# A fused recurrence and mixture-of-experts layer: earlier tile tables and first weights, three weight buffers first, shared rows turned by TensorE

**Trace summary.** The page is one execution under the profiler, slowest core; times in us unless marked ns, Lnnn a source line. Parts: engine busy times, 40 slices in busy tenths (PEclk is TensorE's granted clock), DMA queues, the critical chain, the costliest instruction groups (busy, mean ns, idle before and its releaser), DMA issues.

```text
span 2362.8 us, 32604 instructions; the slowest of 8 cores (2189.7 to 2362.8 us)
## 1 busy us (share of the span) xinstructions
PE 1834.4 (78%) x9859; PEld 909.7 (38%) x9859; DVE 962.7 (41%) x2236; ACT 697.3 (30%) x1015; POOL 775.8 (33%) x830
## 2 busy tenths in 40 slices
PE   3899999999668333799698998989988980788751
PEld 2444444444334211355354454444544440333320
DVE  4544444443456520133232333333332320248886
ACT  2422222224334111233233333333333320224431
POOL 0000000000344541345254454444544530145561
PEclk9899999999788566899899999999999995898986
DMA  7799999999972076966969779578586799699994
GB/s 185 97 127 131 124 124 124 123 117 157 156 163 79 20 154 184 245 192 146 274 178 245 223 210 254 169 190 231 171 214 180 172 157 91 160 289 340 356 322 175
DMA packets 139751, 428.24 MB, mean 181 GB/s; under 512 B 53406, under 2 KB 53799, under 8 KB 128064
## 3 DMA queue, kind: packets, MB, share of 16 engines
q0 software_dynamic: 96432, 292.03, 62.3%
q1 hardware_dynamic: 43152, 134.14, 16.8%
HBM read 1042.78 MB, written 155.21 MB: 507 GB/s over the span
## 4 chain that ended last, share of the span: by engine, by line
PE 31%; DMA 18%; DVE 5%; issue 4%; SPq 4%; POOL 2%; ACT 1%; DVEq 0%; POOLq 0%; ACTq 0%
DMA wb<-pc,widx 12%; PE pu L997 9%; PE pyy L1010 9%; PE pg L987 9%; SPq L968 4%; DVE acc L1344 3%; DMA row<-y,slot 3%; PE pxt L977 2%; DMA wb<-wf,widx 2%; PE pht L1019 1%; PE psd L1237 1%; POOL xg L904 1%; DVE mid L1331 1%; POOL wb L910 1%; DVE acc L1378 1%
## 5 line engine op out<-in xcount | busy, mean ns | idle before, releaser
L450 PE MATMUL pj<-xn_fm,wa 128*128 128x512 bf16 x2048 | 455.2, 386 | 17.2 <-DMA wa<-wa 10.1
L997 PE MATMUL pu<-wb,xT 128*128 128x512 bf16 x1272 | 325.2, 402 | 138.7 <-DMA wb<-pc,widx 138.7
L987 PE MATMUL pg<-wb,xT 128*128 128x512 bf16 x1272 | 304.1, 382 | 44.2 <-DMA wb<-wf,widx 41.7
L1010 PE MATMUL pyy<-wb,hT 128*128 128x512 bf16 x1272 | 308.0, 386 | 38.3 <-DVE hT L1105 38.3
L450 PEld LDWEIGHTS pj<-xn_fm,wa 128*128 128x128 bf16 x2048 | 202.8, 99 | 268.5 <-issue 35.4
L1114 DVE TENSOR_TENSOR hd<-sg,pu 128x512 bf16<-128x512 f32 x159 | 109.5, 688 | 427.2 <-PE pu L997 426.9
L1050 ACT ACTIVATE ys<-pyy 128x512 f32<-128x512 f32 x159 | 94.9, 597 | 598.9 <-PE pyy L1010 522.0
L910 POOL DMA_INDIRECT wb<-wf,widx x159 | 157.7, 992 | 280.9 <-PE pu L997 266.1
L904 POOL DMA_INDIRECT xg<-ln,xidx x159 | 159.9, 1006 | 266.2 <-PE pxt L977 243.1
L997 PEld LDWEIGHTS pu<-wb,xT 128*128 128x128 bf16 x1272 | 122.3, 102 | 268.4 <-issue 166.5
L916 POOL DMA_INDIRECT wb<-pc,widx x159 | 157.6, 991 | 166.6 <-PE pyy L1010 156.0
(11 more groups left out here) (205 smaller groups left out, 1751.9 us busy)
## 6 DMA issues: line engine op xcount, KB each, us to landing
y<-ys SPq DMA_DIRECT2D x159, 512.0 KB
pc<-wp POOLq DMA_DIRECT2D x48, 1024.0 KB, 67.9
wa<-wa POOLq DMA_DIRECT2D x16, 1024.0 KB, 48.7
wout_sb<-x SPq DMA_DIRECT2D x16, 512.0 KB, 7.6
xc<-x SPq DMA_DIRECT2D x16, 512.0 KB, 26.6
x<-x SPq DMA_DIRECT2D x16, 512.0 KB, 19.3
x1f<-x SPq DMA_DIRECT2D x16, 512.0 KB, 11.4
out<-ot SPq DMA_DIRECT2D x16, 512.0 KB, 8.3
```

The lines of the kernel that those rows point to most:

```text
L450: last = t.matmul(pj[n % 6][:, :], wa[hc % 3][:, kc, k, :], xn_fm[:, kc, tt * 512:(tt + 1) * 512], start=(kc == 0), stop=(kc == DC - 1))
L987: last = t.matmul(pg[:, :], xT[k % 2][:, c, :], wb[l][:, 512 * c:512 * c + 512], start=(c == 0), stop=(c == DC - 1))
L997: last = t.matmul(pu[:, :], xT[k % 2][:, c, :], wb[l][:, 4096 + 512 * c:4608 + 512 * c], start=(c == 0), stop=(c == DC - 1))
L1010: last = t.matmul(pyy[:, 512 * h:512 * h + 512], hT[k % 2][:, c, :], wb[l][:, w0:w0 + 512], start=(c == 0), stop=(c == 3))
```

**Starting point.**

- time, median of 3 runs: 2376.98 us (2370.69 to 2399.08)
- profiled execution: its own time: 2364.38 us
- profiled execution: span of the slowest core (core 0): 2362.8 us
- spans of the 8 cores: 2362.8, 2194.9, 2323.6, 2197.5, 2214.2, 2189.7, 2296.5, 2235.9 us
- granted TensorE clock, mean of core 0: 0.888
- TensorE (PE) busy: 1834.4 us (78%)
- VectorE (DVE) / ScalarE (ACT) / GpSimd (POOL) busy: 962.7 / 697.3 / 775.8 us
- chain that ended last: PE 31%, DMA 18%, DVE 5%, issue 4%, SyncE's queue 4%
- in it, gathers of `wb` from `pc`: 12%
- TensorE idle before the up product, for `pc` weights: 138.7 us

**Reference program.**

```python
x = x + LN(attn(LN(x)))          # x: 8 x 2048 x 1024
x = x + LN(ffn(LN(x)))

def attn(x):                     # gated linear recurrence
    xn = rms_scale * x / (norm(x) + EPS) * split_scale
    K = sigmoid(xn @ W_K); u, g_in, g_out = split(xn @ W_ugg, 3)
    u = u * sigmoid(g_in) * (1 - K)
    h[t] = K[t - 1] * h[t - 1] + u[t]
    return (h * sigmoid(g_out)) @ W_out + x

def ffn(x):                      # 32 experts, 8 of them for each token
    scores = sigmoid(x @ gate_w.T)
    idx = top 8 of scores + bias within the best 2 of 4 groups
    w = 2.5 * scores[idx] / sum(scores[idx])
    final = sum over k of w[k] * (silu(x @ gate[idx[k]].T) * (x @ up[idx[k]].T)) @ down[idx[k]].T
    return final + (silu(x @ shared_gate.T) * (x @ shared_up.T)) @ shared_down.T
```

**Modification.**

1. The lists of steps begin as 0 1 2, 0 1 2 3, then 0 to 4 in turn (before: 0 1, 0 1 2, 0 1 2 3, then in turn).
2. The weights of expert 0 are loaded by plain DMAs into `wb[0]` in the output stage; the first gather into it moves nothing where the first tile is of expert 0. For this, four of the five weight buffers, `gated` and `wout`, and the last stage's rows share one array, `big`.
3. In the output stage, selection, ranks, places and lists follow the product by fewer turns of the loop, and the counts and tile tables stand directly behind the last selection, ahead of the last places and runs. The gathers of the token table and of the second list's gate weights move to the end of that stage's block.
4. The transposing load of the first 512 rows for the shared expert goes; the rows are loaded plainly into the `xg` buffers, turned by TensorE and copied by ScalarE behind the last steps. The shared gate and up weights are loaded in 16 pieces at steps 20 to 140, not in 8 from step 124 on.
5. At the start the small constants are loaded behind two blocks of x, not four, and `cvec` and the mean of the gate weights are made earlier or later as the diff shows. The array `none` uses a buffer of the first stage's weights.

```diff
-    lists = [l for r in range(2, LISTS) for l in range(r)]
-    lists += [l for _ in range((NST - len(lists)) // LISTS) for l in range(LISTS)]
+    lists = [l for r in range(3, LISTS) for l in range(r)]
+    lists += [k % LISTS for k in range(NST - len(lists))]
...
+            x_rows(0)
+            x_rows(1)
+            d_const.on(y.dma_start(rms[:, :], rms_d), 16)
+            d_const.on(y.dma_start(spl[:, :], spl_d), 16)
             d_const.on(y.dma_start(gw[:, :, :], gw_d), 16)
             d_const.on(y.dma_start(gbb[:, :], gb_d), 16)
-            d_const.on(y.dma_start(rms[:, :], rms_d), 16)
-            d_const.on(y.dma_start(spl[:, :], spl_d), 16)
+            for i in range(2, 8):
+                x_rows(i)
...
+    wb = [big[:, l * (NF + NP) * CH:(l + 1) * (NF + NP) * CH] for l in range(LISTS - 1)]
...
+            g.wait_ge(t_y.sem, NTOK)
+            d_w0.on(g.dma_start(wb[0][:, 0:NF * CH], wf_d[0:128, :]), 16)
+            g.wait_ge(d_pc.sem, 16 * NCAST)
+            d_w0.on(g.dma_start(wb[0][:, NF * CH:], pc_d[0:128, :]), 16)
+            scatter(NTOK - 4)
+            places(NTOK - 2)
+            scatter(NTOK - 3)
+            scatter(NTOK - 2)
+            scatter(NTOK - 1)
+            g.wait_ge(d_w0.sem, 32)
+            g.wait_ge(v_idx.sem, 1)
+            gather_gate(g, begin[0], last_weight)
+            gather_updown(g, begin[0], last_weight)
+            g.wait_ge(d_sc.sem, 16 * NTOK)
+            g.wait_ge(v_e0.sem, 1)
+            for h, m in ((0, 128), (1, 32)):
+                d_tok.on(g.indirect_dma_start(
+                    tokt[0:m, h, :], None, tok_d.rearrange("(a b) c -> a (b c)", b=128),
+                    bass.IndirectOffsetOnAxis(ap=trow[0:m, h:h + 1], axis=0), bounds_check=last_tile, oob_is_err=False), 16)
+            gather_gate(g, begin[1], last_weight)
...
-            for i in range(NTOK + 5):
-                if i < NTOK:
-                    residual(i)
-                if i >= 6:
-                    run(i - 6)
-                if i <= NTOK:
-                    variances(i)
-                if 3 <= i < NTOK + 3:
-                    select(i - 3)
-                if i < NTOK:
-                    stream(i)
-                if 1 <= i <= NTOK:
+            for i in range(NTOK):
+                residual(i)
+                variances(i)
+                if i >= 2:
+                    keys(i - 2)
+                reciprocals(i)
+                stream(i)
+                if i >= 3:
+                    run(i - 3)
+                if i >= 1:
+                    select(i - 1)
                     normed(i - 1)
-                if 4 <= i < NTOK + 4:
-                    keys(i - 4)
...
+            variances(NTOK)
+            reciprocals(NTOK)
+            keys(NTOK - 2)
+            run(NTOK - 3)
+            select(NTOK - 1)
+            tile_experts()
+            keys(NTOK - 1)
+            run(NTOK - 2)
+            weight_rows()
             run(NTOK - 1)
...
+            normed(NTOK - 1)
...
-            g.wait_ge(v_idx.sem, 1)
-            gate(begin[0])
-            g.wait_ge(d_sc.sem, 16 * NTOK)
-            g.wait_ge(v_e0.sem, 1)
-            for h, m in ((0, 128), (1, 32)):
-                d_tok.on(g.indirect_dma_start(
-                    tokt[0:m, h, :], None, tok_d.rearrange("(a b) c -> a (b c)", b=128),
-                    bass.IndirectOffsetOnAxis(ap=trow[0:m, h:h + 1], axis=0), bounds_check=last_tile, oob_is_err=False), 16)
-            g.wait_ge(d_pc.sem, 16 * NCAST)
-            updown(begin[0])
...
             g.wait_ge(d_ln2.sem, 16 * NTOK)
             g.wait_ge(v_tok.sem, 1)
             rows(0)
             rows(1)
-            for l in range(1, LISTS):
-                gate(begin[l])
-                updown(begin[l])
-                rows(l + 1)
+            updown(begin[1])
+            g.wait_ge(v_e1.sem, 1)
+            rows(2)
+            gate(begin[2])
+            updown(begin[2])
+            for n in range(3, XR):
+                rows(n)
             g.wait_ge(t_xt.sem, 1)
             rows(XR)
             for t in range(NST):
+                for l in range(3, LISTS):
+                    if t == begin[l] - 5:
+                        gate(begin[l])
+                        updown(begin[l])
                 after = STEPS[t][3]
-                if t + 1 + XR < NST:
+                n = t + 1 + XR
+                if n < NST + 4:
                     g.wait_ge(t_xt.sem, t + 2)
-                    rows(t + 1 + XR)
+                if n < NST:
+                    rows(n)
+                elif n < NST + 4:
+                    d_xg[n % XR].on(g.dma_start(xg[n % XR][:, :], ln2_d[128 * (n - NST):128 * (n - NST) + 128, :]), 16)
...
-                if t >= 124 and t % 4 == 0 and t < 156:
-                    g.wait_ge(t_dn.sem, t)
-                    q = (t - 124) // 4
-                    src, dst = (shg_d, shg) if q < 4 else (shu_d, shu)
-                    q %= 4
-                    d_shw.on(g.dma_start(dst[:, 2 * q:2 * q + 2, :], src[:, 2 * q:2 * q + 2, :]), 16)
+                if 20 <= t < 148 and t % 8 == 4:
+                    q = (t - 20) // 8
+                    src, dst = (shg_d, shg) if q < DC else (shu_d, shu)
+                    q %= DC
+                    d_shw.on(g.dma_start(dst[:, q, :], src[:, q, :]), 16)
...
-                if t == NST - 12:
-                    y.wait_ge(d_ln2.sem, 16 * NTOK)
-                    d_lt.on(y.dma_start(lnT0[:, :, :], ln2_d[0:512, :], transpose=True), 16)
...
+                if k >= NST:
+                    n = 128 * (k - NST)
+                    s_xt.on(s.activation(lnT0[:, :, n:n + 128], pxt[k % 2][:, :, :], AF.Copy))
+                    return
...
             turn_hidden(NST - 1)
+            turn(NST + 1)
             down(NST - 1)
+            turn(NST + 2)
+            turn(NST + 3)
```

More of the change, by code:

```diff
@@ L61 @@
 STEPS, FIRST = visits()
+NCONST = 13 + len(FIRST) - 1
 class Signal:
@@ L282, in build @@
     pj = [ps(sB, f"pj{i}", [128, 512]) for i in range(6)]
-    NPRE = [3 if hc % 2 else 2 for hc in range(HCN)]
+    NPRE = [3 if hc % 4 == 3 else 2 for hc in range(HCN)]
     def precast(g, n):
@@ L400, in _ @@
             v.wait_ge(v_const.sem, n)
-            for j in FIRST:
+            for j in FIRST[1:]:
                 v_const.on(v.memset(notstart[:, j:j + 1], 0.0))
@@ L557, in build, with gather_gate, gather_updown @@
     prk = ps(sC, "prk", [128, 512])
+    wb = [big[:, l * (NF + NP) * CH:(l + 1) * (NF + NP) * CH] for l in range(LISTS - 1)]
+    begin = [[x[0] for x in STEPS].index(l) for l in range(LISTS)]
+    def gather_gate(g, t, last_weight):
+        l, _, j, _ = STEPS[t]
+        d_wg[l].on(g.indirect_dma_start(
+            wb[l][:, 0:NF * CH], None, wf_d, bass.IndirectOffsetOnAxis(ap=widx[:, j:j + 1], axis=0),
+            bounds_check=last_weight, oob_is_err=False), 16)
+    def gather_updown(g, t, last_weight):
+        l, _, j, _ = STEPS[t]
+        d_wp[l].on(g.indirect_dma_start(
+            wb[l][:, NF * CH:(NF + NP) * CH], None, pc_d, bass.IndirectOffsetOnAxis(ap=widx[:, j:j + 1], axis=0),
+            bounds_check=last_weight, oob_is_err=False), 16)
     with nc.Block(no_gpsimd_drain=True) as block:
@@ L580, in _ @@
             n = sum(NPRE)
-            for i in range(NTOK + 6):
-                if i >= 6:
[L583 to L591, removed]
+            for i in range(NTOK):
+                if i >= 4:
+                    scatter(i - 4)
+                if n < NCAST:
+                    if i >= 1:
+                        g.wait_ge(t_y.sem, i)
+                    precast(g, n)
+                    n += 1
+                if i >= 2:
+                    places(i - 2)
+            g.wait_ge(t_y.sem, NTOK)
[18 more added lines that the diff above has]
+            gather_gate(g, begin[1], last_weight)
         @block.sync
@@ L654, in _ @@
             t.wait_ge(d_wout.sem, 64)
-            for i in range(NTOK + 5):
-                if i < NTOK:
-                    if i >= 2:
-                        t.wait_ge(v_s.sem, i - 1)
-                    t_y.on(product(i, 0, HCN))
-                if 1 <= i <= NTOK:
-                    turn(i - 1)
[L662 to L667, removed]
-                if 4 <= i < NTOK + 4:
-                    ranks(i - 4)
-                if i == NTOK + 3:
-                    t_cnt.on(t.matmul(prk[:, 256:256 + NE], onesb[:, :], selcum[:, NTOK, :], start=True, stop=True))
+            for i in range(NTOK):
+                if i >= 2:
+                    t.wait_ge(v_s.sem, i - 1)
+                t_y.on(product(i, 0, HCN))
+                if i >= 1:
+                    turn(i - 1)
+                if i >= 3:
+                    lists(i - 3)
+                if i >= 2:
+                    ranks(i - 2)
+                if i >= 1:
+                    logits(i - 1)
+            turn(NTOK - 1)
+            lists(NTOK - 3)
+            ranks(NTOK - 2)
+            logits(NTOK - 1)
+            t.wait_ge(v_sel.sem, NTOK)
```

(101 more changed lines are left out.)

87 lines of the change are left out of this document (37 added, 50 removed).

**After the run.** New time over old: 0.9168, so faster.

The changed kernel takes 2165.70 us (median of 4 runs, 2163.16 to 2173.95) against 2373.84 us before (4 runs, 2354.57 to 2399.08). The ratio is 0.9168, 95% interval 0.9115 to 0.9221. It is faster by 208 us of the medians.

A forecast was written before the change was run, and what follows sets the result against it. It took the bound to change by stage: TensorE in the expert stage (810.4 of 898 us), a chain of gathers before it, SyncE's queue near its end. 40 + 60 = 100 us off 2376.98 gave about 2277, put at 2280, range 2215 to 2340.

The forecast's parts named there:

- the two places it named: Start of the expert stage, 40 us to be gained, and near its end around the transposing load, net 60 us.
- the sum, 100 us: Whole kernel: 40 us at the expert stage's start plus 60 near its end, off 2376.98 us.
- near the end, net 60: Around the transposing load: 120 us with 50.02 of TensorE work shrink to 55; 65 go, about 5 return.
- of the 67 us I keep 40: Expert stage start near 855 instead of 922; steps two and three wait again for lists 1 and 2.
- the sooner constants I count as nothing: Kernel start: loading the small constants sooner was counted as no gain.
- The step that took the order of the lists for a matter of the start alone: Expert stage start: only three lists queued at first, counted within the 40 us kept there, with no separate term.
- its rival: Expert stage: spread shared weights and three lists changing expert nearly together lengthen some eight waits by about 15 us; 2400 us, chance 0.04.

**Why the prediction was wrong.**

The prediction said 2280 us, 2215 to 2340; the time is 2165.7. The direction and the two places it named are right, and the sum, 100 us, is less than half of the gain.

**Main cause.** The largest part of the 208 us is that one load, which transposes the first 512 rows for the shared expert, no longer stalls cores 0, 2 and 6 near the end of the expert stage. It held SyncE's queue, and with it the stores of expert results, for 88, 72 and 74 us on these three. With only this load replaced by turns on TensorE the kernel before took 2294.5 us; with only the shared weights spread over the expert stage it took 2288.5; untouched it took 2373.8. Either ends the stall on these three cores, so there it was the meeting of the two, worth 79 to 85 us of medians, or 94 to 103 us by the ratios. The next is the order of the steps: with the old order put back in the changed kernel it took 2217.4 us, 52 more (26 by the ratios). The third is four casting copies fewer in the first stage: with them put back it took 2209.0, 43 more (51 by the ratios). These effects needn't add exactly, since each was measured with different neighbours.

**The step "near the end, net 60" was right in mechanism and too small.** It read one window and one hold, 88.13 us, and valued it by the stage's own ratio of TensorE's work. Measured, core 0 gained 73 us of span from the turned rows alone: 65 within the expert stage (1193.3 to 1128.4 us) and about 10 behind it (307.3 to 296.9), less 2 at its start. It also named only the transposing load and SyncE's queue, where the shared weights loading at the same time were needed for the stall, and the weight gathers of another queue were held up too (33.00 us).

**The step "of the 67 us I keep 40" was right in mechanism and too small.** It took 67 us from a start at 855 instead of 922, and gave 27 back for waits in the second and third step. The 922 is where the dead stretch ends; the first gate product stood at 862.2 before and at 811.1 after. Counted on core 0 from the last output product, the second down product came 72.5 us sooner (160.4 to 87.9), the third 59.3, and the 24th, of 159, 55.4. So the loss it foresaw came, and 55 us were kept, not 40. Without the early loads of expert 0 the first gate product was 9 us later; with the old order of steps the 24th down product was 16 us later.

**The step "the sooner constants I count as nothing" failed.** The first product came 9.6 us sooner and the first stage ended 24.4 us sooner (526.1 to 501.7), and 23 of these are still there at the end of the output products (768.8 to 745.6). Fifteen come after the first product, and four casting copies moved from the first stage to the output stage, which the prediction passed over, are more than enough for them: put back, they cost 17 us at that point and 23 at the first gate product of core 0. The profile of the kernel before showed the DMA engines busy for nine tenths or more in all but the first two of the nine slices of that stage (97% over the whole of it), a sign that bytes taken out of it would count.

**The step that took the order of the lists for a matter of the start alone failed.** The prediction counted it in the start of the expert stage, and its rival in longer weight waits. It was worth 52 us, all on the core that sets the time, and 35 of them come behind the 24th step, for which the prediction had no term. The expert stage of core 0 took 1108.2 us with the old order in the changed kernel and 1055.3 with the new one, and the waits for `pc` weights ahead of the up product were 133.6 us and 87.6. (The kernel before had 138.7, but 33.0 of them belong to the transposing load.) On core 1 these waits were 60.9 us with the old order and 77.6 with the new one, and its span grew from 2118.9 to 2162.0 us, so the rival's lengthening did happen, on a core that had room for it.

**What the steps on the stall and on the order have in common** is that the sum was made from one core alone, while the time is the maximum of eight. The table of spans, with 173 us between the cores (2189.7 to 2362.8), was in view and wasn't used, and TensorE is busy for nearly the same time on both (1834 us on core 0, 1811 on core 5): core 0 carried a cost that core 5 didn't. Behind the 24th step core 0 gained 110 us and core 5 lost 14; the turned rows give 65 of the 110 and the order 35.

Left open: what fills the last 10 of these 110 us, why the expert stage's weight waits fell mostly on core 0 with the old order, and why the casting copies cost 43 us at the end when core 0 shows 23 and core 3 34 at the first gate product.

**What to carry to other kernels.**

When the time is that of the slowest of several cores, compare the same line on the slowest and on the fastest before adding up terms; a load that holds its queue for 88 us on one core and 13 on another is a first suspect, and an edit that only reshuffles waits between cores can be worth 50 us. Before calling a small edit neutral, look at what bounds the stage it sits in: in a stage whose DMA engines are 97% busy, four copies of 1 MB moved out of it paid 17 us, more than the 9.6 by which the first product came sooner. Where two transfers meet, undo each alone: if either one gives the whole gain, the cost was the meeting. Then look at every core again, since here a long hold remained on one core after one of the two had been moved away.

**What the runs showed of the hardware.**

A transposing load of 512 x 1024 bf16 has two very different prices. It held SyncE's queue for 5 to 8 us on 14 of 16 cores in the two kernels where the shared weights were asked for well before it, and for 49 and 68 us on the other two; with those weights in flight it held it for 13 to 27 us on five cores and 72 to 88 us on three. In the two long cases looked at by windows the DMA engines are counted fully busy and move 86 and 73 GB/s while TensorE stands mostly idle, and in the first of them a load of another queue came 33 us late as well. All five long ones were on cores with even numbers (0, 2 and 6 before; 4 with the shared weights spread; 6 with the load put back in the changed kernel). In the last of these kernels core 6 had the longest span in every run. Two kernels are few for the even numbers to be more than chance, and what decides which core is caught wasn't found.

Four casting copies of 1 MB more in a stage whose DMA engines are 97% busy lengthened the landing of a 1 MB weight load from 36.6 to 48.7 us (medians over the 16 loads of core 0), and a small scatter behind such copies held GpSimd for 22.0 us where the longest such wait was 8.5.
